# Denominators moved into the last attention units, a new order of small jobs, and three unread products: a four-layer kernel on one core

## The diff under test

In layer 0, the denominators 4 and 5 are computed inside the last turns of the unit loop, from banks that are free there, the logarithm and exponential of number 4 go into ACT's last turn, and ACT instead of DVE copies out the last unit's second turned block. One tap of the convolution goes from DVE to PE (three and five instead of two and six). In layer 2 the jobs of the first periods stand in another order, nearly one in a period, with the semaphores and the scratch halves (`low_half`) that this order needs. In the linear attention PE computes three products that nothing reads (`filler`), two of 512 columns and one of 256, ahead of waits.

```diff
-PE_TAPS = (1, 7)
-DVE_TAPS = (0, 2, 3, 5, 6, 8)
+PE_TAPS = (1, 5, 7)
+DVE_TAPS = (0, 2, 3, 6, 8)
...
-L2_JOBS = {0: (("heads", 3, 0),), 1: (("nproj", 1, 0), ("nproj", 1, 1), ("gated", 0, 0)), 3: (("values", 0, 0), ("values", 0, 1)),
-           4: (("centre", 0, 0), ("centre", 0, 1)), 5: (("proj", 2, 0), ("centred", 0, 0)), 6: (("proj", 2, 1),), 7: (("proj", 3, 0),),
-           8: (("proj", 3, 1), ("split", 2, 0)), 9: (("variance", 0, 0), ("split", 3, 0)), 10: (("variance", 0, 1),),
+L2_JOBS = {0: (("heads", 3, 0),), 1: (("nproj", 1, 0), ("gated", 0, 0)), 2: (("nproj", 1, 1),), 3: (("proj", 2, 0),), 4: (("proj", 2, 1),),
+           5: (("centre", 0, 0),), 6: (("centre", 0, 1), ("centred", 0, 0), ("split", 2, 0)), 7: (("values", 0, 0),), 8: (("values", 0, 1),),
+           9: (("proj", 3, 0),), 10: (("proj", 3, 1),), 11: (("variance", 0, 0),), 12: (("variance", 0, 1), ("split", 3, 0)),
...
+        def low_half(j):
+            return lw[j if j < 2 else 3 - j]
...
         def den_bank(i):
-            return 7 if i < 4 else i
+            return 7 if i < 5 else (3, 6, 5)[i - 5]
...
+        DEN1 = {30: 4, 31: 5}
...
+                elif s in DEN1:
+                    if DEN1[s] == 4:
+                        pe.wait_ge(sem("lv"), 2)
+                        pe.wait_ge(sem("acc0"), acn[7])
+                    else:
+                        pe.wait_ge(sem("tt0"), HG * NU)
+                    denominator(DEN1[s])
...
             pe.wait_ge(sem("acc0"), acn[-1])
-            denominator(4)
-            denominator(5)
             pe.wait_ge(sem("taps_ready"), 1 + len(PE_TAPS))
...
             denominator(6)
-            pe.wait_ge(sem("lv"), 2)
             denominator(7)
...
                 elif kind == "proj":
                     if k == 0 and i == 2:
-                        pe.wait_ge(sem("vev2"), 1)
+                        pe.wait_ge(sem("yg"), 4)
...
                 elif kind == "variance":
-                    pe.wait_ge(sem("sp2"), 6)
+                    pe.wait_ge(sem("vev2"), 1)
...
                 elif kind == "values":
                     if i == 0 and k == 0:
-                        pe.wait_ge(sem("yg"), 4)
+                        pe.wait_ge(sem("sp2"), 6)
...
-            pe.wait_ge(sem("kc"), 1)
+            def filler(n):
+                mm(ps[:, cen_bank(3, 0), 0:n], cen, h5[:, 0:n])
+
+            pe.wait_ge(sem("kc"), 2)
             mm(ps[:, 0, 0:128], ww(r_tab, W3A, "wo3"), cen)
             mm(ps[:, 0, 128:129], cen, vv("bo3")).then_inc(sem("go"), 1)
+            filler(TILE)
             pe.wait_ge(sem("go_ev"), 1)
...
             key_values(0, range(8))
+            filler(TILE)
             key_out(0)
             query_out(0)
+            filler(TILE // 2)
             attend(0)
...
+            def inverse0(i):
+                act.wait_ge(sem("den"), i + 1)
+                nc.scalar.activation(rec(i), ps[:, den_bank(i), :], ACT.Ln).then_inc(sem("lnd"), 1)
+                act.wait_ge(sem("lnd"), i + 1)
+                nc.scalar.activation(rec(i), rec(i), ACT.Exp, scale=-1.0).then_inc(sem("rec"), 1)
...
+                if s == NU:
+                    act.wait_ge(sem("og0"), 4)
+                    inverse0(4)
                 if s <= NU:
                     turned0(s - 1, 0)
+                if s == NU:
+                    turned0(s - 1, 1)
...
-                    act.wait_ge(sem("sp2"), j + 1)
+                    act.wait_ge(sem("sp2"), 4)
...
-                if j == 2:
+                if j == 3:
                     act.wait_ge(sem("nlo"), 1)
...
-                if s <= NU:
+                if s < NU:
                     turned0(s - 1)
```

More of the change, by code:

```diff
@@ L1179, in turned0 @@
                     act.wait_ge(sem("pv0"), nblk[u - 1])
-                nc.scalar.activation(pt[0:n, 3 * (u % 2) + kb, :], ps[0:n, 4, :], ACT.Copy).then_inc(sem("ptA"), 1)
+                nc.scalar.activation(pt[0:n, 3 * (u % 2) + kb, :], ps[0:n, 4 + kb % 2, :], ACT.Copy).then_inc(sem("ptD" if kb == 1 else "ptA"), 1)
             def take0(group):
@@ L1275, in low2 @@
                     act.wait_ge(sem("pj2"), 2 * j + 2)
-                    act.wait_ge(sem("sp2"), j + 1)
+                    act.wait_ge(sem("sp2"), 4)
                 else:
                     act.wait_ge(sem("pj2"), 2 * t + j + 1)
-                if j == 2:
+                if j == 3:
                     act.wait_ge(sem("nlo"), 1)
-                nc.scalar.activation(lw[j % 2][:, half], ps[:, bank:bank + 2, :][:, half], ACT.Identity,
+                nc.scalar.activation(low_half(j)[:, half], ps[:, bank:bank + 2, :][:, half], ACT.Identity,
                                      bias=vv(("lbq_", "lbk_")[a] + str(pr)), scale=vv(("ls_q", "ls_k")[a])).then_inc(sem("low2"), 2 if t is None else 1)
[L1284 to L1289, removed]
+            for i in range(5, 8):
+                inverse0(i)
             for t in range(2):
@@ L1485, in high2 @@
                 v.scalar_tensor_tensor(stkr[:, 0, a, pr, :].rearrange("p (b n) -> p b n", b=2)[:, half], ps[:, bank:bank + 2, :][:, half],
-                                       vv(f"b{'qk'[a]}2_{pr}"), lw[j % 2][:, half].bitcast(F32),
+                                       vv(f"b{'qk'[a]}2_{pr}"), low_half(j)[:, half].bitcast(F32),
                                        ALU.add, ALU.subtract).then_inc(sem("sp2"), 2 if t is None else 1)
```

## What the kernel has to compute

```python
# L0: attention over 7x7 neighbourhoods, 8 heads, then gate and layer norm
attn = jnp.einsum('bijnd,bijnpqd->bijnpq', q, kn) + bias[None]
a = jax.nn.softmax(attn.reshape(B, H, W, NH, K * K), axis=-1)
out = jnp.einsum('bijnpq,bijnpqd->bijnd', a, vn) @ proj_w + proj_b
y = x + out * gate
y = (y - mu) / jnp.sqrt(var + 1e-05) * ln_g + ln_b
# L1: depthwise 3x3 convolution whose centre tap is replaced by the residual
out = conv(x, kernel * mask, feature_group_count=ch) + x
# L2: full attention of all positions, 8 heads of 16, keys and values reflected-padded
energy = jnp.einsum('bhdq,bhdk->bhqk', q, k)
out = jnp.einsum('bhdk,bhqk->bhdq', v, softmax(energy))
out = gamma * out + x
# L3: Fourier mixing, then linear attention without a softmax, then the MLP
x = _ln(x + _afno(_ln(x)))
k = _ln(k, lnk_g, lnk_b); v = _ln(v, lnv_g, lnv_b)
kv = jnp.einsum('bhnd,bhne->bhde', k, v) / N
x = _ln(x + (jnp.einsum('bhnd,bhde->bhne', q, kv)) @ wo.T + bo)
x = x + gelu(x @ w_up.T + b_up) @ w_down.T + b_down
```

## Where the time went without the edit

| | before |
|---|---|
| time, median of 3 (lowest to highest) | 508.24 us (507.17 to 508.64) |
| time of the profiled execution, and its span | 510.39 us, 508.6 us |
| PE busy | 477.5 us (94%) |
| DVE busy | 372.8 us (73%) |
| ACT busy | 345.7 us (68%) |
| POOL busy | 109.7 us (22%) |
| chain that ended last, by engine | PE 77%, ACT 8%, DVE 7%, issue 4% |

### One profiled run, no edit

How to read it: one execution, slowest core, us unless ns; L and a number is a source line. 1 busy time by engine, 2 the same in 40 slices (tenths; PEclk the granted TensorE clock), 3 DMA queues, 4 the chain that set the end, 5 groups by cost and what they waited for, 6 DMA issues and landing times.

```text
span 508.6 us, 10578 instructions
## 1 busy us (share of the span) xinstructions
PE 477.5 (94%) x4066; PEld 266.4 (52%) x4066; DVE 372.8 (73%) x716; ACT 345.7 (68%) x668; POOL 109.7 (22%) x126
## 2 busy tenths in 40 slices
PE   5899999999899799999999999999999898898997
PEld 2576676566434233343333333336764676656885
DVE  1556765557868899879798999983656548748995
ACT  2688888978644478778788888992666436347442
POOL 4010000131367399330203000060460000000000
PEclk9999999999899789999999999999999999589999
DMA  8900000210001410023142000005000000000001
GB/s 270 424 25 2 1 3 1 58 28 2 1 0 30 75 24 2 3 43 63 26 77 50 2 2 3 2 2 217 1 3 1 2 1 0 0 2 0 21 23 41
DMA packets 7569, 19.47 MB, mean 38 GB/s; under 512 B 3168, under 2 KB 3296, under 8 KB 7136
## 3 DMA queue, kind: packets, MB, share of 16 engines
q1 hardware_dynamic: 7520, 18.81, 13.4%
HBM read 11.86 MB, written 1.05 MB: 25 GB/s over the span
## 4 chain that ended last, share of the span: by engine, by line
PE 77%; ACT 8%; DVE 7%; issue 4%; POOL 1%; DMA 1%; SPq 0%; ACTq 0%; POOLq 0%; DVEq 0%
PE ps L470 70%; PE ps L651 7%; DVE mx L1495 4%; ACT r_p L1172 1%; ACT r_p L1144 1%; ACT r_p L1146 1%; ACT r_p L1180 1%; ACT r_p L1328 1%; DMA xt<-in_xT 1%; POOL x L1937 1%; DVE r_p L1708 0%; DVE r_prt L1712 0%; POOL x L1915 0%; ACT r_prt L1306 0%; PE ps L1007 0%
## 5 line engine op out<-in xcount | busy, mean ns | idle before, releaser
L1495 DVE TENSOR_REDUCE mx<-ps 128x2 f32<-128x1024 f32 x128 | 153.5, 1217 | 14.1 <-PE ps L470 13.6
L1328 ACT ACTIVATE r_p<-ps 128x512 f32<-128x512 f32 x256 | 138.8, 598 | 26.0 <-PE ps L470 15.5
L470 PE MATMUL ps<-r_p,r_v 128*32 128x256 f32 (+3 forms) x1344 | 94.6, 367 | 0.8 <-ACT r_o L1332 0.7
L470 PE MATMUL ps<-stkr 57*128 57x512 f32 x384 | 82.1, 460 | 3.4 <-DVE mx L1495 2.1
L1579 DVE CUSTOM_DVE_ANT_0 r_p<-ps,r_tab 128x209 f32<-128x209 f32 (+1 forms) x128 | 45.0, 401 | 31.1 <-PE ps L470 31.1
L470 PEld LDWEIGHTS ps<-stkr 57*128 57x128 f32 x384 | 33.8, 190 | 55.2 <-ACT r_p L1328 32.9
L1172 ACT ACTIVATE r_p<-r_p,mx 128x209 f32<-128x209 f32 (+1 forms) x128 | 57.3, 485 | 6.5 <-DVE mx L1579 6.3
L470 PEld LDWEIGHTS ps<-r_p,r_v 128*32 128x32 f32 (+3 forms) x1344 | 28.2, 108 | 49.5 <-ACT r_p L1328 33.6
L651 PE MATMUL ps<-cst,r_p 128*95 128x128 f32 (+2 forms) x320 | 44.7, 280 | 3.1 <-ACT r_p L1172 1.6
L651 PEld LDWEIGHTS ps<-cst,r_p 128*95 128x95 f32 (+2 forms) x320 | 36.7, 150 | 18.3 <-ACT r_p L1172 8.1
L1180 ACT ACTIVATE r_p<-ps 95x512 f32<-95x512 f32 (+2 forms) x48 | 28.3, 589 | 10.7 <-PE ps L651 10.5
(11 more groups left out here) (208 smaller groups left out, 742.8 us busy)
## 6 DMA issues: line engine op xcount, KB each, us to landing
r_tab<-in_tab SPq DMA_DIRECT2D x4, 836.0 KB, 13.3
r_tab<-in_w SPq DMA_DIRECT2D x1, 2688.0 KB, 9.0
stkr<-nhi SPq DMA_DIRECT2D x32, 64.0 KB, 2.4
cst<-in_cst SPq DMA_DIRECT2D x1, 1252.5 KB, 18.1
r_tab<-in_tab SPq DMA_DIRECT2D x2, 532.0 KB, 6.9
r_tab<-in_tab SPq DMA_DIRECT2D x1, 1064.0 KB, 9.6
xt<-in_xT SPq DMA_DIRECT2D x4, 256.0 KB, 6.9
r_stk<-x SPq DMA_DIRECT2D x16, 64.0 KB, 2.0
```

The lines of the kernel that those rows point to most:

```text
L470: return nc.tensor.matmul(out, lhsT, rhs, start=start, stop=stop, **kw)
L1328: nc.scalar.activation(pa2[:, u % 12, :], ps[:, l2_bank(u), :], ACT.Exp).then_inc(sem("exp2"), 1)
L1495: v.tensor_reduce(mx[:, o:o + 2], ps[:, bank:bank + 2, :], AXIS.X, ALU.max).then_inc(sem("p1" if i % 8 < 7 or i // 8 >= POOLED else "p8"), 1)
```

## On the chip

The kernel now needs 1.4% less time.

The changed kernel takes 502.11 us (median of 4, 501.31 to 503.13); beside it the kernel before took 508.21 us (median of 4, 507.17 to 508.64). By these medians it is 6.1 us or 1.2% faster; the ratio on record, which is not the quotient of the two medians, is 0.9862, 95% interval 0.9833 to 0.9890. 502.0 us with a range of 498.8 to 506.6 had been predicted. The profiled execution of the changed kernel took 501.99 us (span 500.2), while that of the kernel before (510.39 us, span 508.6) lies 2.2 us above its median, so the two traces differ by 8.4 us and the medians by 6.1.

What follows compares the result with a forecast made beforehand. PE was taken to bound the kernel, held up by short waits and a clock falling to 1.2 GHz behind them. Sum: 508.2 - 0.4 - 2.5 - 3.3 = 502.0 us, range 498.8 to 506.6.

Steps and rivals of the forecast that it cites:

- The linear attention: Linear attention: unread products fill PE's idle time and keep full clock; -4.3 us if it holds, -3.3 us weighed.
- the full term: Linear attention at full clock: four entries 1.8 us less, key and small products about 2.5 us more; -4.3 us.
- the discount: Linear attention: -4.3 us if the clock holds, weighed to -3.3 us with the chance that it falls later.
- The jobs of layer 2: Layer 2's jobs: one in a period keeps DVE fed and removes the variance's 1.69 us wait; -2.5 us, limited by DVE.
- The wait forecast in its place: Layer 2's jobs: a shorter wait, about 1 us, appears where the values now wait for DVE's split.
- The end of layer 0: End of layer 0: 1.95 us of denominators leave the path, about 0.9 and 1.8 us come back, partly hidden; net -0.4 us.
- the three terms: End of layer 0 -0.4 us, jobs of layer 2 -2.5 us, linear attention -3.3 us as weighed.

## Review

### Why the prediction was right

**Main cause.** Most of the gain is TensorE's clock in the linear attention. The three unread products keep PE busy in waits, and the granted clock, 0.51 for 14 us before, is 1.00. From the first small product to the MLP this stretch takes 22.72 us instead of 27.50, 4.8 us of a gain of 6.1. With the unread products alone taken out of the changed kernel it takes 27.51 us again, and the kernel 506.2 us instead of 502.1. The unread products themselves delay no product behind them by more than 0.01 us.

**The linear attention, forecast -4.3 us, weighed down to -3.3 us for the chance that the clock falls all the same.** The mechanism was right and the full term near the measured -4.8 us; the discount was too large. All twelve executions that had the three unread products and the new job order, of three kernels, ran at 0.992 or above as a whole. The ten with the unread products and the old job order ran at 0.982 to 0.993; the traced one of them held full clock in the linear attention (22.71 us) and lost it behind the jobs. The forecast gave as the reason that PE's idle time of 1.2 us stands right ahead of the fall. That was too simple. With only that idle time filled, the clock fell 8.1 us into the stretch instead of 3.7, behind waits of 1.14 and 0.44 us, and half of the gain was lost (25.23 us). With it open and the two later waits filled, the traced execution held the clock (22.71 us); by the clock of the whole execution, four of ten did, at 502.6 to 503.8 us, and six did not, at 505.7 us and above. So no single wait of the row decides it, and the same instructions can end either way; what decides is not shown. The Trainium skill, "TensorE: Matmul & The Clock Gate", section "A second HAM failure mode: psum-queue depth-cycling", tells of a kernel in which frequent short idle times between groups of products make the clock swing between its two levels. This case's trace agrees in that the fall to 0.51 came behind waits of which none exceeded 1.21 us; it shows one fall and one rise in the row and no swinging.

**The jobs of layer 2, forecast -2.5 us.** Measured -2.2 us between the two traces, and 2.35 us when the old order alone was put back. The mechanism was right: PE's wait of 1.7 us for DVE's late split is gone, and about half of the gain is idle time of PE, the other half the products of the variance, which now run at full clock. The wait forecast in its place, about 1 us ahead of the values, measured 1.03 us. Another, 0.92 us for ACT's logarithm of the variance, had not been named; it stands where PE had waited 1.09 us for DVE. The clock that falls behind the jobs is not what this stretch is limited by: it took 32.46 us both with 0.67 granted behind the jobs and in an execution at full clock. It shows later: from there to the linear attention the execution at full clock took 251.1 us, the others with the new order 252.1 to 253.0 us. With the old order put back the clock stayed low for longer, this later part took 253.5 us, and the whole kernel 505.6 us instead of 502.1. That is 3.5 us by the medians and 3.6 us by these two stretches of the traces, more than the 2.5 us forecast for the jobs; the forecast had counted their own stretch alone.

**The end of layer 0, forecast -0.4 us.** Measured -0.44 us. The nearness is luck, for two steps were wrong and cancel. The forecast took 1.95 us of denominators off the path, put 0.9 us back, and added 1.8 us for the third tap, which makes +0.75 us; it came to -0.4 us only by holding that PE waits ahead of the last denominators anyway, so that some 1.15 us of the tap would be hidden. None of it was hidden: the tap costs 1.71 us. Against that the denominators in PE's idle time and the last copy on ACT give 1.29 us (forecast 1.05), and another 0.86 us, not forecast at all, comes back because the clock had fallen in the last units before and does not now. The tap spares nothing either: with the taps shared as before, DVE is done 0.2 us before PE needs the result, and this stretch takes 14.54 us instead of 16.25. So the tap gives away most of what the rest of this part wins. With the taps alone put back the kernel took 499.9 us (499.5 to 502.0), the changed kernel 502.1 us (501.3 to 503.1).

**The sum.** The three stretches measured -0.44, -2.18 and -4.78 us, or -7.4 us, against the -6.2 us that was summed. The long steady part of layer 2 took back 0.7 us between the traces. What is left, -6.7 us, stands against -6.1 us of the medians. The direction and the largest mechanism were foreseen; the nearness of 502.0 us predicted to 502.11 us measured is partly luck: the three terms were forecast 1.2 us too small, mostly by the discount for the clock, and what was not forecast, the 0.7 us of the steady part and 0.6 us between traces and medians, went the other way.

**Still open.** What decides, from one execution to the next, whether the clock falls behind the same instructions. Whether two of the three unread products, chosen otherwise, would hold it each time was not tried.

### What to carry to other kernels

Where a row of small dependent products shows half clock, look at the whole row and not at the longest gap: here three unread products, each nearly as long as the wait that it fills, gave back 4.8 us at no visible cost, though waits of 0.16 to 0.75 us beside them stayed open, and one alone gave back half. Judge such a change by the granted clock of several executions, since a partial filling can look whole in one profile. A transfer of work between engines should be checked at the instruction that waits for both; here moving a tap to PE cost its full 1.7 us, because DVE would have been in time.

### What the runs showed of the hardware

- In the linear attention of the kernel before, PE's clock fell to 1.2 GHz at 434.0 us. In the 3.7 us ahead PE had waited once for 1.21 us and once for 0.16 us; in the 14 us at half clock, in which it was busy 11.9 us, no wait exceeded 0.93 us.
- With the same instructions ahead of it, the fall came in one execution and not in another: behind an idle 1.43 us in the last units in the trace of before but not when the denominators and the last copy were put back as before, and behind an idle 1.21 us in the linear attention without unread products but not with the two later ones. The Trainium skill, "TensorE: Matmul & The Clock Gate", section "What's actually happening", says of the change to full clock at a kernel's start that its moment varies from run to run. The traces agree for a later one: behind layer 2's jobs, with the same instructions from the projections on, the first products at full clock again stand 36.7 us behind the projections in the changed kernel and 37.7 us in the one with the taps put back. They also show that whether the clock falls at all varies (0.976 to 0.997 as a whole for one kernel's ten executions).
- The first eight entries on the loaded input took 6.71 us in one trace and 5.33 us in another, from starts at 4.75 and 4.44 us; no instruction of this stretch was changed. How much of the spread between executions of one kernel this makes is not shown, as each kernel was traced once.
